# A gated cross-attention and feed-forward block: the final sum is formed in the product's own buffer and stored by token tile

### What is the reference?

```python
x = x + jnp.tanh(g_xattn[0]) * _L0_xattn_ref(_layernorm(x, axis=-1), ctx_2048, mask_BxSxS2_ff0, ...)
x = x + jnp.tanh(g_ffn[0]) * _L0_ffn_ref(_layernorm(x, axis=-1), ...)
return x
```

### Which lines change?

The product y2 and the final sum share one place, and each tile has its own: tile 0 uses y2 (in the tail a part of `x_plus`), tile 1 the place of x's integers in `raw_o` (in the tail again a part of `x_plus`). The sum goes there and not to x2. The output is stored in two transfers of 256 KB, each with a semaphore, tile 1 first in the steady steps. `x2_add` waits for the final sum of the step before and no longer for the store; the integers of x wait for the store of tile 1; the product waits for the store of its own tile and no longer for the sum of the tile before.

```diff
+        def y2_of(d, t):
+            if d == NB + 1:
+                return x_plus[:, 1, t, :]
+            return y2[:, :] if t == 0 else x_plus[:, 0, 0, :] if d == NB else raw_o[:, 2, :]
...
                 def out_store(slot):
+                    t = slot
                     if b > 2:
-                        sp.wait_ge(s["out_ready"], 1 + 2 * (b - 2))
-                        sp.dma_start(out[bass.ds(b - 3, 1)].rearrange("o (t p) c -> p (o t) c", p=P), x2[:, :, :]).then_inc(s["stored"], 16)
+                        sp.wait_ge(s["out_ready"], 1 + 2 * (b - 3) + t + 1)
+                        sp.dma_start(out[bass.ds(b - 3, 1)][:, t * P:(t + 1) * P, :].rearrange("o p c -> p (o c)"),
+                                     y2_of(b - 1, t)).then_inc(s[f"stored_{t}"], 16)
...
-                k.o_turn(0); k.o_turn(1); k.out_store(0); k.x_turn(0); k.x_turn(1); k.x2_turn(0); k.x2_turn(1); k.x_load(0); k.t_turn(0)
+                k.o_turn(0); k.o_turn(1); k.out_store(1); k.out_store(0); k.x_turn(0); k.x_turn(1); k.x2_turn(0); k.x2_turn(1); k.x_load(0); k.t_turn(0)
...
-            sp.wait_ge(s["out_ready"], 1 + 2 * (NB - 1))
-            sp.dma_start(out[bass.ds(NB - 2, 1)].rearrange("o (t p) c -> p (o t) c", p=P), x2[:, :, :]).then_inc(s["stored"], 16)
-            sp.wait_ge(s_last["out_ready"], 1 + 2)
-            sp.dma_start(out[bass.ds(NB - 1, 1)].rearrange("o (t p) c -> p (o t) c", p=P), x_in[:, :, :]).then_inc(s["stored"], 16)
-            sp.wait_ge(s["stored"], 16 * NB)
+            for b, done, first in ((NB, s["out_ready"], 1 + 2 * (NB - 2)), (NB + 1, s_last["out_ready"], 1)):
+                for t in range(NT):
+                    sp.wait_ge(done, first + t + 1)
+                    sp.dma_start(out[bass.ds(b - 2, 1)][:, t * P:(t + 1) * P, :].rearrange("o p c -> p (o c)"),
+                                 y2_of(b, t)).then_inc(s[f"stored_{t}"], 16)
+            for t in range(NT):
+                sp.wait_ge(s[f"stored_{t}"], 16 * NB)
...
                 def x2_add(slot):
-                    need(pool, s["stored"], 16 * B2)
+                    if B2:
+                        pool.wait_ge(s["out_ready"], 1 + 2 * B2)
...
-                    pool.tensor_tensor(x2[:, t, :], x2[:, t, :], y2[:, :], ALU.add).then_inc(f["out_ready"], 1)
+                    pool.tensor_tensor(y2_of(b, t), x2[:, t, :], y2_of(b, t), ALU.add).then_inc(f["out_ready"], 1)
...
                 def x_int(slot):
+                    need(act, s["stored_1"], 16 * (b - 2))
...
                 def gate_scale(slot):
+                    if not OLD and c == 0:
+                        dve.wait_ge(s["stored_1"], 16 * (NB - 2))
...
                 def y2_scale(slot):
-                    dve.wait_ge(f["out_ready"], 1 + 2 * B2 + t)
-                    if t == 0 and not OLD:
-                        dve.wait_ge(s["out_ready"], 1 + 2 * (NB - 1))
-                    dve.scalar_tensor_tensor(y2[:, :], G_BANK[:, :], ts_[:, 1, t:t + 1], wd_scale[:, :], ALU.mult,
+                    if OLD and not (b == NB and t):
+                        need(dve, s[f"stored_{t}"], 16 * B2)
+                    dve.scalar_tensor_tensor(y2_of(b, t), G_BANK[:, :], ts_[:, 1, t:t + 1], wd_scale[:, :], ALU.mult,
                                              ALU.mult).then_inc(f["y2_ready"], 1)
                     if not OLD:
                         dve.wait_ge(f["y2_ready"], 1 + 2 * B2 + t + 1)
-                        dve.tensor_tensor(x2[:, t, :], x2[:, t, :], y2[:, :], ALU.add).then_inc(f["out_ready"], 1)
+                        dve.tensor_tensor(y2_of(b, t), x2[:, t, :], y2_of(b, t), ALU.add).then_inc(f["out_ready"], 1)
```

More of the change, by code:

```diff
@@ L203, in build @@
         x2_centred x2_scaled mag_ready sum_ready q8_ready x2T_ps x2T_ready g_ps u_ps g_ready u_ready tanh_done
-        u_scaled gu_ready t_ready t_scaled tT_ps tT_out_dve tT_out_act d_ps y2_ready out_ready stored""".split()
+        u_scaled gu_ready t_ready t_scaled tT_ps tT_out_dve tT_out_act d_ps y2_ready out_ready stored_0 stored_1""".split()
         s = {n: sem(n) for n in names}
-        s_last = {n: sem(n + "_last") for n in names[names.index("oqT_ps"):names.index("stored")]}
+        s_last = {n: sem(n + "_last") for n in names[names.index("oqT_ps"):names.index("stored_0")]}
         block = stack.enter_context(nc.Block())
@@ L366, in steady_step_order @@
             def steady_step_order(k):
-                k.o_turn(0); k.o_turn(1); k.out_store(0); k.x_turn(0); k.x_turn(1); k.x2_turn(0); k.x2_turn(1); k.x_load(0); k.t_turn(0)
+                k.o_turn(0); k.o_turn(1); k.out_store(1); k.out_store(0); k.x_turn(0); k.x_turn(1); k.x2_turn(0); k.x2_turn(1); k.x_load(0); k.t_turn(0)
                 k.t_turn(1); k.t_turn(2); k.ctx_load(0); k.t_turn(3); k.t_turn(4); k.t_turn(5); k.mask_load(0)
             def tail_order(k):
-                k.o_turn(0); k.o_turn(1); k.out_store(0); k.x2_turn(0); k.x2_turn(1); k.t_turn(2); k.t_turn(0); k.t_turn(1); k.t_turn(3)
+                k.o_turn(0); k.o_turn(1); k.out_store(1); k.out_store(0); k.x2_turn(0); k.x2_turn(1); k.t_turn(2); k.t_turn(0); k.t_turn(1); k.t_turn(3)
                 k.t_turn(4); k.t_turn(5)
```

### Where does the old version spend its time?

The page is one execution under the profiler, slowest core; times in us unless marked ns, Lnnn a source line. Parts: engine busy times, 40 slices in busy tenths (PEclk is TensorE's granted clock), DMA queues, the critical chain, the costliest instruction groups (busy, mean ns, idle before and its releaser), DMA issues.

```text
span 566.8 us, 9844 instructions
## 1 busy us (share of the span) xinstructions
PE 443.5 (78%) x3000; PEld 271.9 (48%) x3030; DVE 487.4 (86%) x1254; ACT 460.9 (81%) x1129; POOL 226.4 (40%) x204
## 2 busy tenths in 40 slices
PE   0397495988898889888988987899889975962945
PEld 0274374555545654565456544564556442531312
DVE  5999789988799889988988798879987987789994
ACT  5679799998989798889898988899889985973451
POOL 4432262004552455245524651546155512442620
PEclk9999897999999999999999999999999999896868
DMA  7942352112213221322133203220421011000111
GB/s 254 386 145 77 105 149 56 39 57 39 56 23 87 74 57 22 87 76 57 26 85 74 57 19 90 76 56 16 94 74 20 19 34 57 19 1 0 26 27 75
DMA packets 62085, 39.52 MB, mean 70 GB/s; under 512 B 47568, under 2 KB 53712, under 8 KB 62032
## 3 DMA queue, kind: packets, MB, share of 16 engines
q1 hardware_dynamic: 58432, 31.67, 20.7%
q0 software_dynamic: 2176, 7.22, 4.2%
q10 hardware_dynamic: 1424, 0.01, 0.1%
HBM read 23.87 MB, written 4.19 MB: 50 GB/s over the span
## 4 chain that ended last, share of the span: by engine, by line
DVE 36%; ACT 15%; POOL 14%; issue 11%; PE 8%; DMA 6%; SPq 1%; DVEq 0%; ACTq 0%; POOLq 0%
POOL up L473 5%; POOL up L463 4%; ACT prob L660 3%; DVE q L1209 3%; POOL x L442 3%; DVE ts L1487 3%; ACT q_last L660 2%; DVE q_last L1310 2%; DVE rows L1426 2%; DVE prob L1310 2%; DVE t_sb L1204 2%; DVE stats L1416 2%; DMA t_sb<-in_L_ffn_w_up_dram,index 2%; ACT rows L576 2%; DVE x2s L1431 2%
## 5 line engine op out<-in xcount | busy, mean ns | idle before, releaser
L463 POOL TENSOR_TENSOR up<-up,wgu_scale 128x512 f32<-128x512 f32 (+1 forms) x42 | 52.1, 1241 | 81.4 <-ACT up L640 81.4
L669 ACT ACTIVATE probT<-bank_h 128x512 f32<-128x512 f32 x128 | 68.5, 588 | 1.1 <-PE bank_h L892 0.9
L660 ACT ACTIVATE prob<-prob,neg_max 128x256 f32<-128x256 f32 x128 | 63.3, 497 | 5.5 <-DVE neg_max L1310 5.5
L660 ACT ACTIVATE q_last<-q_last,neg_max 128x256 f32<-128x256 f32 x128 | 63.4, 500 | 0.5 <-DVE neg_max L1310 0.3
L473 POOL TENSOR_TENSOR up<-gate,up 128x512 f32<-128x512 f32 (+1 forms) x42 | 59.5, 1423 | 3.7 <-DVE gate L1365 1.5
L478 POOL TENSOR_TENSOR x<-x,y 128x512 f32<-128x512 f32 x14 | 19.9, 1424 | 101.8 <-DVE y L1500 101.8
L1310 DVE CUSTOM_DVE_ANT_0 prob<-bank_h,mask_sb 128x256 f32<-128x256 f32 x128 | 47.4, 420 | 13.0 <-PE bank_h L833 13.0
L892 PE MATMUL bank_h<-ident,prob 128*128 128x128 f32 x256 | 39.4, 288 | 14.9 <-ACT prob L660 14.8
L1310 DVE CUSTOM_DVE_ANT_0 q_last<-bank_h,mask_sb 128x256 f32<-128x256 f32 x128 | 47.4, 417 | 0.0
L919 PE MATMUL bank_o<-probT,v_sb 128*32 128x256 f32 x512 | 36.0, 400 | 14.4 <-DVE v_sb L1238 8.0
L833 PE MATMUL bank_h<-kf,qf 32*128 32x256 f32 x512 | 36.7, 400 | 11.7 <-ACT probT L669 11.3
(11 more groups left out here) (235 smaller groups left out, 1199.0 us busy)
## 6 DMA issues: line engine op xcount, KB each, us to landing
x_in<-in_x_dram SPq DMA_DIRECT2D x8, 512.0 KB, 3.6
c_in<-in_ctx_dram SPq DMA_DIRECT2D x8, 512.0 KB, 3.8
out_dram<-x SPq DMA_DIRECT2D x7, 512.0 KB, 3.0
mask_sb<-in_mask_BxSxS_ff_dram SPq DMA_DIRECT2D x8, 256.0 KB, 3.1
t_sb<-in_L_ffn_w_down_dram SPq DMA_DIRECT2D x2, 704.0 KB, 5.8
t_sb<-in_L_ffn_w_down_dram POOLq DMA_DIRECT2D x2, 704.0 KB, 6.8
kf<-in_L_xattn_wq_dram SPq DMA_DIRECT2D x1, 1024.0 KB, 10.9
wkT<-in_L_xattn_wk_dram SPq DMA_DIRECT2D x1, 1024.0 KB, 13.7
```

The costliest lines, as they stand in the source:

```text
L463: pool.tensor_tensor(up[:, c % 2, 0:w], up[:, c % 2, 0:w], wu_scale[:, off:off + w], ALU.mult).then_inc(f["u_scaled"], 1)
L660: ins = act.activation(prob_of[slot4][:, t, :], prob_of[slot4][:, t, :], ACT.Exp, bias=neg_max[:, slot4, t:t + 1], scale=-1.0, accum_out=r ...
L669: act.activation(probT[:, (slot + 3) % 4, :, :].rearrange("p a b -> p (a b)"), HEAD_BANK[(slot + 3) % 4][:, :], ACT.Copy).then_inc(s["turn ...
```

### What were the times without the change?

| | |
|---|---|
| median of three runs | 568.79 us (568.49 to 568.90) |
| the profiled execution | 568.58 us, span 566.8 us |
| VectorE busy | 487.4 us, 86% of the span |
| ScalarE busy | 460.9 us, 81% |
| TensorE busy | 443.5 us, 78% |
| GpSimd busy | 226.4 us, 40% |
| DMA share of the chain that ended last | 6% |

### What was predicted before the run?

It took steady steps, where the change acts, as bound by a chain from VectorE through GpSimd and ScalarE and back. Gains 0.74 + 0.34 + 0.3 = 1.4 us, less 0.2 us, gave 567.6 us, range 566.6 to 569.1.

### Did it help?

| | before | after |
|---|---|---|
| median | 568.49 us (567.92 to 568.90, 5 runs) | 564.85 us (564.21 to 567.17, 5 runs) |
| the profiled execution | 568.58 us, span 566.8 us | 564.85 us, span 563.0 us |

What follows compares the result with a forecast made beforehand.

Steps and rivals of the forecast that it cites:

- The wait for the store: Start of sum x2, steps at 186 us and next: removing its wait for an earlier output store gains 0.74 and 0.34 us.
- the second product as the releaser: Step at 186 us: the page names it, but the first sum doesn't need it; wait put down to the store.
- A later wait eats some of the gain: Taken off the summed gain of 1.4 us: 0.2 us.
- The last store: End of kernel: last store of 512 KB becomes 256 KB, 0.3 us less, as most of 2.7 us is not bytes.
- VectorE's waits: The waits that go on VectorE were over long before; no gain counted for them.
- The strongest way to the other side: Five steps lose 0.3 us each: ScalarE's integers of x wait for a half's store; 570.2 us; slower by over 0.2%: 0.13.

### Why the forecast had the direction right and the size too small

The kernel became about 2.8 us faster by the ratio (3.64 us by the medians, 568.49 to 564.85 us), and three things that the traces show add up to 2.9 us: a stall of VectorE in step 5 that the old kernel had and the new one has not, 1.22 us; the sum x2 that no longer waits for the store, 1.03 us; the last store in halves, 0.65 us. (The traces are cut at the start of GpSimd's first final sum of each step.) The main cause, the largest of the three, was not in the forecast at all. A second pair of traces of the two kernels gives 1.25, 0.76 and 0.75 us for the same three.

**The wait for the store (forecast 0.74 + 0.34 us): right in its mechanism, and in its size for this pair of traces.** The forecast took the distance from the end of the first product to the start of the sum x2, less a normal 0.14 us, in each step. Steps 3 and 4 became 0.69 and 0.34 us shorter, and the sum now starts 0.14 to 0.15 us behind the product in each. That the profile named the second product as the releaser in step 3 was rightly not believed: in the new kernel the second product ends at 188.39 + 0.75 = 189.14 us, and the sum starts at 188.43. With the wait put back in the new kernel the two steps took 1.4 us more and no other step did. That step 3 fitted so well is partly luck: the late start there was 0.88 us in the trace that the forecast read, 0.54 us when the same old kernel ran again, and 1.2 us in the old kernel with two waits less on VectorE.

**A later wait eats some of the gain (forecast 0.2 us off): wrong, but small.** The two steps kept 1.03 us of the 1.08 us to their ends.

**The last store (forecast 0.3 us): mis-sized.** From the issue to the end of the span it took 3.15 us with 512 KB and 2.48 us with 256 KB; the end of the kernel became 0.65 us shorter, and with the last block stored whole again it was 21.03 us, as before (21.08 us). The forecast took 0.3 us, as most of the 2.7 us from issue to landing was to be no matter of bytes. The half landed in 2.0 us, so 256 KB were worth 0.7 us; as an estimate from these two sizes, the bytes of the whole store make up about half of its 2.7 us. The Trainium skill, in DMA: Bandwidth & Descriptors, section Anatomy of one DMA — SWDGE (gpsimd) path, fits a transfer on GpSimd's path by about 2.0 us fixed plus its bytes at 436 GB/s. Taken over to this store, which SyncE issued, that rule gives an estimate of 0.6 us for the halving; the 0.67 us measured here are close to it.

**What the forecast left out: the instruction stream (1.22 us).** The forecast said that VectorE's waits were over long before, and put their change at nothing. The waits held nothing up indeed, but each is an instruction. The new kernel has one less ahead of each of the two products y2 of step 2, and so every VectorE instruction of the steps 3 to 7 moved up by two places. In the old kernel VectorE's third product t_sb of step 5 (128x384, from th and up) was number 959 in its stream, counted from 0 by the trace's records; it was issued 0.40 us behind its last wait, where its like in other steps takes 0.05 us. So it came 0.05 us behind a GpSimd instruction of 1.27 us in place of 0.3 us ahead of it, and took 1.62 us and not 0.56 us. The step took 57.30 us; in the new kernel, with the instruction at place 957, 56.08 us. Two experiments show that the shift of this instruction by two places does it. The old kernel without two idle waits of VectorE lost the stall, step 5 took 56.04 us, and the kernel was faster by 0.2% (ratio 0.9981, 0.9964 to 0.9998). The new kernel with two idle waits more got the stall, and step 5 took 57.30 us (ratio to the old kernel 0.9959, against 0.9928 for the new kernel on another chip). When the new kernel had both the wait for the store and the whole last store put back, the stall was still gone (step 5 took 56.08 us).

The stall stood in the old trace: the third t_sb product of a step took 557 to 559 ns in the other steady steps and 1625 ns in step 5, and the chain of waits went through it, with 0.40 us of "issue" ahead of it. The forecast's rows came only from the stretches around the edited lines. That two waits less would remove the stall could not be read there.

**The strongest way to the other side (570.2 us; its own terms, five steps of 0.3 us on 568.79 us, give 570.3): did not come about.** It held that ScalarE's integers of x, which now wait for the store of one half, would start late if a half took as long as a whole. The half landed in 2.3 us (median), and in step 3 the integers start 2.80 us after its issue, where they started 2.79 us after that of the whole before.

**What stays open.** Why the old kernel's instruction at place 959 is issued 0.35 us late is not shown, but the kept traces narrow it. A place by itself does not make an instruction late: in the new kernel another VectorE instruction stands at 959, behind a reduction of 1.62 us, and starts on time, 0.03 us behind it. And the place has a fellow 128 further on: in the three traces with the stall, number 1087 starts 0.17 us behind an instruction of 0.15 us, where its like in other steps takes 0.04 us, and in the other five traces another instruction stands at 1087 and is on time. At both places the queue that carries instructions moves packets of 8 KB. One started 0.7 to 0.9 us behind the start of number 959 in the traces with the stall, and 0.9 to 1.2 us ahead of it in the others. So the fetch of VectorE's instructions is the suspect, but no run tests it.

Some 0.8 us between the first two traces, ahead of step 3, in step 6 and in the tail, have no known cause. They are somewhat larger than what differs there between two executions of one kernel (step 6: 57.48 and 57.68 us before, 57.18 and 57.40 us after), and aren't credited to the change.

### What carries over to other kernels?

A wait that holds nothing up is not nothing. Adding or taking away one shifts the stream of its engine, and in this tightly timed kernel that made and broke a collision worth more than each part of the change that was forecast. So look in the trace of before for single instructions far above their like on the chain of waits, and hold the forecast's range open by their cost. To find where a small gain comes from, cut both traces at one fixed event per step and compare step by step. To see whether a stall belongs to a change or to the place in the stream, shift the stream with idle waits in both kernels.

### What did the runs show of the hardware?

A VectorE product of two operands in SBUF that started 0.05 us behind a GpSimd product did not share with it: it ended 0.40 us behind that one's end and took 1.62 us in place of 0.56 us, while the GpSimd instruction took 1.27 us, as most of its form do. When VectorE started first by 0.3 us, it took its 0.56 us and GpSimd's took 1.40 us. The Trainium skill, in SBUF — State Buffer, section SBUF: two separate sides, says that the port pair which both share is an exclusive lock for the whole instruction and that the loser blocks; the traces agree in that the second to start was the one held up. Here the start 0.05 us behind in place of 0.3 us ahead cost VectorE 1.06 us.

One VectorE instruction was issued 0.35 us late at place 959 of the stream in three traces of two different kernels, and the same instruction at place 957 was not in five traces of the others. In the three, the instruction at place 1087, 128 further, was late too, by 0.13 us. Another instruction at place 959, behind one of 1.62 us, was on time.
